# A fused attention, mixture-of-experts and gated-delta-rule block: another order of the first transfers and of VectorE's first work

**Profile.** How to read it: one execution, slowest core, us unless ns; L and a number is a source line. 1 busy time by engine, 2 the same in 40 slices (tenths; PEclk the granted TensorE clock), 3 DMA queues, 4 the chain that set the end, 5 groups by cost and what they waited for, 6 DMA issues and landing times. The chain is left out here.

```text
span 1922.0 us, 37266 instructions
## 1 busy us (share of the span) xinstructions
PE 1702.6 (89%) x10900; PEld 1428.7 (74%) x10900; DVE 1285.5 (67%) x3780; ACT 916.3 (48%) x3071; POOL 953.0 (50%) x2159
## 2 busy tenths in 40 slices
PE   2898979996658999999999999999999998879994
PEld 1666658775447888888887888888888876768773
DVE  3787754233786888878877878888878873334334
ACT  1777741232536456456555555555555542321231
POOL 1666623332175575566466466457457455104332
PEclk9999979998688999999999999999999998869997
DMA  9600001333011111211211211211211111301334
GB/s 267 200 0 0 1 1 50 103 102 137 3 26 28 29 39 46 42 39 32 45 37 33 45 37 32 45 37 36 50 26 39 48 30 48 139 1 61 99 110 166
DMA packets 147832, 110.97 MB, mean 58 GB/s; under 512 B 109184, under 2 KB 129024, under 8 KB 146880
## 3 DMA queue, kind: packets, MB, share of 16 engines
q1 hardware_dynamic: 140832, 90.13, 17.6%
q0 software_dynamic: 6816, 18.65, 2.7%
HBM read 79.61 MB, written 34.26 MB: 59 GB/s over the span
## 5 line engine op out<-in xcount | busy, mean ns | idle before, releaser
L1358 DVE SCALAR_TENSOR_TENSOR arena<-bank,convw,arena 128x255 f32<-128x255 f32 (+2 forms) x768 | 328.1, 476 | 14.4 <-ACT arena L1348 5.2
L1334 PE MATMUL bank<-xT,big 128*128 128x256 f32 x1024 | 247.4, 387 | 3.3 <-issue 2.2
L1618 POOL TENSOR_TENSOR arena<-arena 128x126 f32<-128x126 f32 (+22 forms) x496 | 177.5, 358 | 79.8 <-DMA arena<-in_eye 44.4
L1334 PEld LDWEIGHTS bank<-xT,big 128*128 128x128 f32 x1024 | 191.8, 194 | 27.0 <-issue 2.6
L1620 POOL TENSOR_TENSOR arena<-arena 128x126 f32<-128x126 f32 (+22 forms) x496 | 184.2, 371 | 38.8
L1348 ACT ACTIVATE arena<-bank,convw 128x256 f32<-128x256 f32 x256 | 105.5, 467 | 166.4 <-PE bank L1334 166.3
L724 POOL TENSOR_TENSOR arena<-arena,rsums 128x512 f32<-128x512 f32 x128 | 130.7, 1042 | 90.8 <-DVE rsums L551 90.8
L1764 POOL TENSOR_TENSOR arena<-arena,small 128x1024 f32<-128x1024 f32 x32 | 60.9, 1902 | 211.3 <-DVE small L1756 210.2
L1036 POOL DMA_INDIRECT ys_rows<-arena,dsti x78 | 75.3, 966 | 145.2 <-ACT arena L1044 141.3
L665 ACT ACTIVATE arena<-bank,negmax 128x256 f32<-128x256 f32 x256 | 117.8, 472 | 54.4 <-DVE negmax L545 53.6
L1500 PE MATMUL bank<-big,xT 128*128 128x256 f32 x512 | 126.1, 389 | 0.0
(11 more groups left out here) (318 smaller groups left out, 4304.8 us busy)
## 6 DMA issues: line engine op xcount, KB each, us to landing
wout<-in_wout SPq DMA_DIRECT2D x32, 512.0 KB, 4.2
arena<-xs_rows SPq DMA_DIRECT2D x26, 385.5 KB, 3.3
arena<-ys_rows SPq DMA_DIRECT2D x16, 512.0 KB, 7.2
arena<-u_blocks SPq DMA_DIRECT2D x32, 256.0 KB, 3.8
xs_rows<-in_zero SPq DMA_DIRECT2D x1, 5011.5 KB, 47.8
arena<-in_wde SPq DMA_DIRECT2D x2, 2048.0 KB, 17.6
big<-in_wqkv SPq DMA_DIRECT2D x1, 4096.0 KB, 20.9
u_blocks<-arena SPq DMA_DIRECT2D x128, 32.0 KB, 1.7
```

Source lines behind the costliest of these rows:

```text
L1334: ins = nc.tensor.matmul(b[:, j, :], wqkv[:, k, w0 + j * P:w0 + (j + 1) * P], xT2[:, par, k, :], start=(k == 0), stop=(k == KD - 1))
L1358: ins = nc.vector.scalar_tensor_tensor(y[:, j, back:], b[:, j, 0:T - back], convw[:, 2 * p + s, 2 * e + j, TAPS - 1 - back:TAPS - back], y ...
L1618: psteps.link(nc.gpsimd.tensor_tensor(t, Yb[:, 0:nt, k:k + 1].to_broadcast([P, nt, w]), Ub[:, k, k + 1:].unsqueeze(1).to_broadcast([P, nt, ...
```

**Timings so far.**

- time, median of 3 runs: 1922.87 us (1922.48 to 1922.98)
- time of the profiled execution: 1923.8 us
- its span in the profile: 1922.0 us
- mean granted TensorE clock: 0.945
- TensorE matmul busy: 1702.6 us, 89%
- VectorE busy: 1285.5 us, 67%
- ScalarE busy: 916.3 us, 48%
- GpSimd busy: 953.0 us, 50%
- transferred: 110.97 MB, mean 58 GB/s

**Task.**

```python
x = x + attn(layernorm(x), Wq, bq, Wk, bk, Wv, bv, Wo, bo)      # 16 heads of 16
x = x + ffn(layernorm(x), ...)                                  # 8 experts, top 2, and a shared one
x = x + gdn(layernorm(x), ..., A_log, dt_bias, norm_weight, w_out)
x = x + ffn(layernorm(x), ...)

def attn(x, ...):
    q = split_heads(x @ Wq.T + bq); k = split_heads(x @ Wk.T + bk); v = split_heads(x @ Wv.T + bv)
    p = softmax(q @ k.T * 0.5)
    return merge_heads(p @ v) @ Wo.T + bo

def layernorm(x):
    return (x - mean(x)) / sqrt(var(x) + 1e-5)
# gdn uses g = -exp(A_log) * softplus(a + dt_bias)
```

**Patch.** SyncE issues the same transfers in another order: batch 0's x, `ident` and `qmask`, the eight attention weights with `wo` last, `pick` and `A_log`, the other batches' x, and then the six constants that are left. Each set has a semaphore of its own. VectorE waits for batch 0's x alone and normalises it; then it waits for `ident`, `qmask` and the attention weights and makes `bqm`. Clearing `v`, `identb`, `selG` and the negation of `negA` stand behind that. ScalarE's `Exp` of `negA` stands behind its first copy. TensorE's waits for `consts` and for the last six constants stand behind the attention sublayer. The wait for the other batches' x is now at the head of their statistics.

```diff
@@ all_stats_dve
+            dve.wait_ge(x_rest, 16)
             for i in range(TT, NTILE):
                 ins = nc.vector.bn_stats(lst6[:, i, :], x[:, i, :])
@@ attn_all_dve
-            nc.vector.memset(v.rearrange("p t h n -> p (t h n)"), 0.0)
+            prep_norm(dve, steps, 0, 0)
+            dve.wait_ge(c_first, 2 * 16)
+            dve.wait_ge(w_attn, 8 * 16)
             for half in range(KD):
                 ins = nc.vector.tensor_tensor(bqm[:, half, :], qmask[:, :], bq[:, half:half + 1].to_broadcast([P, 2]), ALU.mult)
             ins.then_inc(bank_clear, 1)
-            prep_norm(dve, steps, 0, 0)
+            nc.vector.memset(v.rearrange("p t h n -> p (t h n)"), 0.0)
+            nc.vector.tensor_copy(identb[:, :], ident[:, :])
+            dve.wait_ge(c_in, 2 * 16)
+            nc.vector.tensor_copy(selG[:, :, :], pick[:, 0:NV].unsqueeze(2).to_broadcast([96, NV, P])).then_inc(consts, 1)
+            dve.wait_ge(astep, 1)
+            steps.link(nc.vector.tensor_scalar(negA[:, :], negA[:, :], -1.0, None, ALU.mult))
             attn_dve(dve, steps, 0, False, True, 1)
@@ attn_all_act
             prep_copy(act, 0, FBANK)
+            act.wait_ge(c_in, 2 * 16)
+            nc.scalar.activation(negA[:, :], negA[:, :], ACT.Exp).then_inc(astep, 1)
             act.wait_ge(bank_clear, 1)
@@ sync
             sp.dma_start(x[:, 0:TT, :], xin[:, 0:TT, :]).then_inc(x_in, 16)
-            for name, dst in (("ident", ident[:, :]), ("upto", upto[:, :]), ("pick", pick[:, :]),
-                              ("desc", desc[:, :, :]), ("qmask", qmask[:, :]), ("normw", normw[:, :]), ("rtc", rtc[:, :]), ("ids", ids[:, :]), ("A_log", negA[:, :]), ("dt_bias", dtb[:, :])):
+            for name, dst in (("ident", ident[:, :]), ("qmask", qmask[:, :])):
+                sp.dma_start(dst, io[name]).then_inc(c_first, 16)
+            for name, dst in (("bq", bq), ("wq", wq), ("wk", wk), ("bk", bk), ("wv", wv), ("bv", bv), ("bo", bo), ("wo", wo)):
+                sp.dma_start(dst, io[name]).then_inc(w_attn, 16)
+            for name, dst in (("pick", pick[:, :]), ("A_log", negA[:, :])):
                 sp.dma_start(dst, io[name]).then_inc(c_in, 16)
-            for name, dst in (("wq", wq), ("wk", wk), ("wv", wv), ("bq", bq), ("bk", bk), ("bv", bv), ("bo", bo), ("wo", wo)):
-                sp.dma_start(dst, io[name]).then_inc(w_attn, 16)
-            sp.dma_start(x[:, TT:, :], xin[:, TT:, :]).then_inc(x_in, 16)
+            sp.dma_start(x[:, TT:, :], xin[:, TT:, :]).then_inc(x_rest, 16)
+            for name, dst in (("upto", upto[:, :]), ("desc", desc[:, :, :]), ("normw", normw[:, :]), ("rtc", rtc[:, :]), ("ids", ids[:, :]),
+                              ("dt_bias", dtb[:, :])):
+                sp.dma_start(dst, io[name]).then_inc(c_rest, 16)
@@ gpsimd
-            pool.wait_ge(x_in, 32)
+            pool.wait_ge(x_in, 16)
             attn_all_pool(pool)
...
-            pool.wait_ge(c_in, 10 * 16)
+            pool.wait_ge(c_rest, 6 * 16)
@@ tensor
-            pe.wait_ge(consts, 1)
+            pe.wait_ge(c_first, 2 * 16)
             pe.wait_ge(w_attn, 8 * 16)
             attn_all_pe(pe)
+            pe.wait_ge(consts, 1)
+            pe.wait_ge(c_rest, 6 * 16)
             pe.wait_ge(w_ffn, 5 * 16)
@@ vector
             nc.vector.memset(parts[:, :, :], 0.0)
-            dve.wait_ge(c_in, 10 * 16)
-            nc.vector.tensor_copy(identb[:, :], ident[:, :])
-            nc.vector.tensor_copy(selG[:, :, :], pick[:, 0:NV].unsqueeze(2).to_broadcast([96, NV, P])).then_inc(consts, 1)
-            dve.wait_ge(astep, 1)
-            steps.link(nc.vector.tensor_scalar(negA[:, :], negA[:, :], -1.0, None, ALU.mult))
-            dve.wait_ge(x_in, 32)
-            dve.wait_ge(w_attn, 8 * 16)
+            dve.wait_ge(x_in, 16)
             attn_all_dve(dve, steps)
+            dve.wait_ge(c_rest, 6 * 16)
@@ scalar
-            act.wait_ge(c_in, 10 * 16)
-            nc.scalar.activation(negA[:, :], negA[:, :], ACT.Exp).then_inc(astep, 1)
             act.wait_ge(w_attn, 8 * 16)
```

More of the change, by code:

```diff
@@ L229, in build @@
         consts, out_done = sem("consts"), sem("out_done")
+        x_rest, c_first = sem("x_rest"), sem("c_first")
+        c_rest = sem("c_rest")
         vstep, astep = sem("vstep"), sem("astep")
```

**Forecast.** The start was taken as bound by transfers, then one chain. TensorE starting at 9.75 instead of 26.14 us gains 16.4, less 0.2 for slower landing: 1922.87 - 16.2 = 1906.7 us, range 1904.0 to 1909.8.

**Effect.** Run time went down by 0.73%.

| | before | after |
|---|---|---|
| time, median | 1922.67 us (1921.79 to 1922.98) | 1908.43 us (1907.15 to 1909.99) |
| ratio after / before | | 0.9927, 95% interval 0.991 to 0.9944 |
| time of the profiled execution | 1923.8 us | 1907.15 us |
| its span | 1922.0 us | 1905.3 us |

The kernel became 14.2 us faster. In a second comparison, against the kernel before on another occasion, it measured 1909.26 against 1922.9 us, 13.6 us faster with the same ratio of 0.9927. The times of the changed kernel spread over about 3 us in the first comparison and over nearly 6 us (1906.65 to 1912.35) in the second.

A forecast was written before the change was run, and what follows sets the result against it.

The forecast's parts named there:

- That the start carries to the end: Start of the kernel: later sublayers wait for the attention, so the gain there, 16.2 us, should reach the end whole.
- What ends the wait: Before TensorE's start: the last attention weight, issued at 5.52 us with 3.8 us to land, arrives last, at 9.3.
- The hand-over of the bias: Between the last weight's landing and TensorE's start: two small bias operations with the hand-over take some 0.4 us.
- 16.4 us by the forecast: TensorE's first transposition: starts at about 9.75 us instead of 26.14, 16.4 us earlier.
- 0.2 us for load on the transfers: First transfers: 0.2 us taken off the gain for a slower landing under more load.
- What was called hidden: Before VectorE's first maximum: clear, two casts and negation, about 2.5 us, fit an 8.35 us gap; other batches' x lands in time.
- The way to slower: Attention: TensorE, busy earlier, gets 0.73 clock later; 60 us of attention cost 22 us more, about 1929 us; slower: chance 0.015.

**Why the prediction was right.**

The measured cause: the first transposition, and with it the whole kernel, waited for transfers that it does not read. In the kernel before, VectorE sat until 20.12 us for the x of seven later batches, and only then cleared a tile and normalised batch 0. In the changed kernel it takes that norm at 3.45 us, while the weights land, and TensorE starts at 10.78 instead of 26.14 us. With the wait for all of x put back alone, TensorE started at 21.93 and the time was 1920.27 us instead of 1908.43.

**That the start carries to the end.** The prediction held that later sublayers only wait for the attention, so that what is won at the start comes out whole. This held. The lead at the first maximum was 13.9 us, at the end of the attention 14.3, and the measured gain is 14.2 (13.1, 13.0 and 13.6 in a second comparison). With the one wait put back, TensorE's start fell back by 11.15 us and the time rose by about 12. Every variant shows the same within about 1 us; the lead at VectorE's first maximum is read from one profile each, the gain is that of the median time over the kernel before:

| variant | lead at the first maximum, us | gain in time, us |
|---|---|---|
| the changed kernel | 13.9 and 13.1 | 14.2 and 13.6 |
| with one early `Exp` on ScalarE | 15.7 | 16.3 |
| with the early `Exp`, and GpSimd waiting for the bias pair | 15.1 | 16.0 |
| with the old order of transfers | 9.6 | 10.1 |
| with the wait for all of x put back | 2.7 | 1.9 |
| the kernel before with the new order of transfers alone | -0.1 | 0.0 |

**What ends the wait.** The prediction took the landing of the last attention weight, at 9.3 us. This was right in kind; it landed at about 9.7, because that transfer took 4.1 us and not 3.8 (3.6 to 4.1 over the profiles with the new order). With the old order of transfers under the new waits, the same weight landed 3.3 us later and the time was 1912.08 us against 1922.17 for the kernel before. So of the gain, about 10.1 us need only the split waits and the moved norm, and the other 3.5 to 4.1 (the gains of 13.6 and 14.2 us, less 10.1) need the new order as well. The size of that second part is not sharp: single times of the two kernels overlap (1909.73 to 1914.14 against 1906.65 to 1912.35), and it rests on TensorE's start, 3.3 us apart. The new order alone brought nothing: 1922.86 against 1922.9 us.

**The hand-over of the bias.** The prediction gave the two bias operations and the signals 0.4 us. They took 1.05 us from 9.73 to TensorE's start at 10.78, because the pair itself took 0.79 us instead of 0.16. GpSimd's addition to batch 0's x was released by the same last weight and ran beside it. With GpSimd made to wait for the pair (and the early `Exp` of the next paragraph), the pair took 0.23 us and GpSimd's additions 3.15 us instead of 1.41, beside VectorE's memset and casts. The Trainium skill, in "SBUF — State Buffer", section "Who interferes with whom", says that a VectorE instruction with two SBUF inputs contends with a GpSimd instruction that reads SBUF. Both instructions here are of that kind, and these durations agree with it.

**The missed step: a table load on the path.** The prediction counted what VectorE does behind the norm and overlooked ScalarE. In the kernel before, ScalarE's table load of 1.28 us stood at 0.73 us, ahead of its first wait, and cost nothing. The change made the copy of the turned batch ScalarE's first operation; the load went with it and ran from 11.95 to 13.23 us, after TensorE's transposition had released the engine. From transposition to first maximum it took 9.66 us instead of 8.20. With one early `Exp` on a tile that nobody reads, the load went back to 0.73 us, the step from transposition to copy fell from 2.46 to 1.18 us, and the first maximum came at 18.64 instead of 20.44 us. The Trainium skill, in "ScalarE: Activation LUTs", section "What ACT_TABLE_LOAD costs", gives, for a switch to a different set of functions, about 1283 ns for the load and a drain of about 1380 ns more. The load agrees at 1.28 us. The drain does not show at this first load of the kernel: the copy started 0.01 us behind it.

What decides where the load stands is not shown. In the kernel before, and in front of the early `Exp`, it ran ahead of the one wait of ScalarE's first operation, although the `Exp` waited for another engine (the load started at 0.73 us, VectorE's clearing of the tile at 0.81). In the changed kernel two waits, for the weights and for TensorE, stand ahead of the first operation, and the load ran behind both.

The sum then reads: 16.4 us by the forecast, less 0.4 for the weight's landing, 0.65 for the bias pair, 1.28 for the table load and 0.2 for slower first matmuls, makes 13.9 us at the first maximum. The forecast took off 0.2 us for load on the transfers; the real losses were 2.5. So the mechanism was right and the centre of the forecast, 1906.7 us, was 1.7 us too fast (2.6 in the second comparison): the time stayed in the range because the range left 3.1 us on that side, not because the table load was foreseen.

**What was called hidden.** The memset, the casts and the negation did fit in front of the first maximum: the negation, last of them, started at 13.97 and VectorE then idled 6.29 us. The other batches' x landed at 16.0 us and was read at 24.12.

**The way to slower.** The prediction's rival was that TensorE, working earlier, would be granted less clock, 0.73 of full speed, for some 60 us of attention, and lose 22 us. It did not occur. Over the first 60 us from TensorE's start the granted clock was 0.94 before, and 0.91 and 0.94 in two profiles of the changed kernel; over the whole attention it was 0.97 before and 0.97 and 0.98 after. From VectorE's first maximum to the last update of x by the attention it took 232.9 and 233.4 us, against 233.3 before. The clock did differ in single stretches later on, but between two profiles of the same kernel too. At the start of the delta rule one profile of the changed kernel had 0.83 granted over 20.5 us and took 107.5 us from its first projection to its first matmul of the z projection; a second profile of the same kernel had 0.67 and took 110.1, as the kernel before had 0.67 and took 110.2. So of the 16.7 us by which the first profiled span is shorter, 13.3 us are there at the start of the delta rule and 3.4 us arise behind it. The second profile has 11.6 us there and none behind it; its span is 11.5 us shorter. The gain has to be read from the repeated times, and the start from its own rows.

**What to carry to other kernels.**

Give each group of first transfers its own semaphore, wait for each group where it is first read, and issue them in that order; here the split waits with the norm moved ahead were worth 10 us alone, the order 3 to 4 us on top, and nothing without the waits. When first operations are moved, look at what was ahead of each engine's first wait by accident: here a table load of 1.28 us was free at 0.73 us and a cost on the path behind the wait for TensorE, and one early operation that nobody reads put it back. Look in the timeline where it stands. Where two profiled spans differ by more than the lead that the changed stretch shows, look for the later stretch that differs and profile the same kernel twice.

**What was not expected of the hardware.**

The 16 first score matmuls took 1.15 us in the changed kernel's first profile and 2.09 in its second, and 2.09 where GpSimd was made to wait, where TensorE started 0.85 us earlier than in the first. The windows view has the clock as 1.00 up to about 24 us in the first profile, in which the very first eight projections took 3.78 us and the next eight 2.00, so at the start of the span the matmuls' durations tell of a change that the granted clock does not. The next 16 score matmuls of the first profile, at 24.97 us, took 2.04 us, about what the slow ones took, and there the granted clock does read less: 0.77 from 24 to 26 us and 0.50, its lower level (1.2 GHz), from 26 to 28. That speaks for the clock in the early stretches too, but it is not shown. This change of pace makes the way from transposition to first maximum take 8.2 to 10.6 us over the profiles of this study (the upper end with the table load on it), and so hides gains of half a microsecond ahead of it.

GpSimd's two additions, which nothing waited for, took 1.41 us beside the bias pair and 3.15 us beside VectorE's memset and casts (3.35 with the wait for all of x put back, where they ran beside the same work). The larger cast of VectorE took 1.74 us there instead of 1.21.
